# TensorE multiplies a constant with itself at 17 places in the first 40 microseconds of a four-layer block

## The chip, the core and the metric

The kernel runs on one core of a Trainium2 chip. The metric is the device time of one execution in microseconds. TensorE's clock has two levels, 1.2 and 2.4 GHz; the profile writes what was granted as a share of the higher one, so 0.50 is 1.2 GHz and 1.00 is 2.4 GHz.

## The reference

Eight tiles of 128 tokens by 256 features go through four residual layers:

```python
x = x + tanh(g_xattn[0]) * xattn0(layernorm(x), ctx)   # 16 heads, q/k RMS-normalised, biases, output projection
x = x + tanh(g_ffn[0])   * ffn0(layernorm(x))          # silu(gate) * up, 1024 wide
x = x + tanh(g_xattn[1]) * xattn1(layernorm(x), ctx, mask)   # one head, masked softmax
x = x + tanh(g_ffn[1])   * ffn1(layernorm(x))          # 16 blocks of 64, top 4 by a router, gelu
```

The context has 128 rows per tile, fewer than the 257 image rows that the first layer splits off, so only its image branch does anything. Everything is float32 with large score scales, so the kernel multiplies either in plain float32 or as two-part (high and low) products.

## The kernel before

The five engines run programs written out by hand. A table `ORDER` lists for each engine its steps, as `A.kv0 A.T0 A.kv1 ...`: a letter for the layer, a name for the step, a number for the tile. A step issues its instructions and waits on semaphores for what it needs. Each engine executes strictly in the order of its list, so a step that waits holds everything behind it on its engine.

The first layer is the part that matters here. For tile n, on TensorE: `A.kv` multiplies context by the k and v weights (two plain float32 products of 512 columns for tiles 0 and 1, six split products for the others) and adds a bias row; `A.T` transposes the normalised x, `A.q` makes q and adds its bias; `A.kT` and `A.qT` transpose k and q (eight float16 transposes each); `A.s` with numbers 2n and 2n+1 makes the scores of half of the heads; `A.mT` transposes the negated row maxima; `D.st` makes the scores again, transposed and with the maximum taken off; `D.pv` multiplies by v. `C.r` is a small setup product. Between them stand steps of the other engines: ScalarE squares, copies and splits (`A.aT`, `A.v`, `A.sq`, `A.qh`, `A.QT`, `A.mT`, and `W.h`, which makes the high parts of weights as these arrive); VectorE scales (`A.kn`, `A.qn`), copies (`A.KT`), takes row maxima (`A.m`, line 650, after which lines 658 and 660 make the two halves of the negated maxima `nm`), and makes low parts of weights (`W.l`); GpSimd takes powers (line 307) and low parts (line 304: `A.kl`, `A.ql`, `W.l`).

PSUM holds W[0], W[1], GG and DM of 1024 columns. In the first layer DM is first used by `D.st2`, well behind the places of the change. `ones1b`, a 128x128 bfloat16 tile of ones, is made by VectorE's first step `c_ones` and was used only in the third layer; the semaphore `ones_ready` counts the pieces of that step.

Of the kernel before, what the change touches and what calls it, by code (L numbers as in the profile page):

```python
# [14 lines left out]

ORDER = {
    "tensor": """
        A.kv0 A.T0 A.kv1 A.q0 A.T1 C.r0 A.q1 A.kT0 A.qT0 A.s0 A.s1 A.kT1 A.qT1 A.T2 A.mT0 A.kv2 A.q2 A.s2 D.st0 A.s3
        D.st1 A.T3 A.mT1 A.kT2 D.pv0 A.qT2 D.st2 A.kv3 A.s4 D.st3 D.oT0 A.q3 A.s5 D.pv1 D.aT0 A.T4 D.oT1 A.mT2 A.q4
        A.kv4 D.o0 D.aT1 A.kT3 D.st4 D.o1 A.qT3 D.st5 A.qT4 D.pv2 A.s6 F.T0 D.oT2 A.s7 D.aT2 A.kT4 D.o2 A.mT3 A.s8  # L20
        D.st6 F.u0 A.s9 D.st7 F.u1 A.mT4 A.T5 D.pv3 A.kv5 D.oT3 A.q5 D.aT3 F.u2 D.o3 F.u3 D.st8 A.qT5 A.kT5 F.u4
        A.s10 D.st9 F.u5 D.pv4 A.s11 F.u6 D.oT4 A.T6 F.d0 D.aT4 A.q6 D.o4 F.d1 A.mT5 F.T1 F.d2 A.kv6 D.st10 F.d3 F.d4
        F.d5 F.d6 D.st11 F.u7 A.qT6 F.u8 A.kT6 D.pv5 A.s12 F.d7 D.oT5 F.u9 A.s13 D.aT5 F.u10 D.o5 F.u11 A.T7 A.mT6
        F.d8 D.st12 A.q7 A.kv7 D.st13 L.T0 F.u12 F.u13 D.pv6 A.kT7 L.sc0 D.oT6 A.qT7 F.u14 D.aT6 A.s14 L.pT0 F.u15
        L.ro0 D.o6 A.s15 F.d9 F.d10 F.d11 A.mT7 F.d12 D.st14 F.T2 F.d13 F.d14 F.d15 D.st15 F.u16 D.pv7 F.u17 F.u18
        L.T1 F.u19 L.sc1 D.oT7 F.u20 D.aT7 F.u21 D.o7 F.u22 L.pT1 F.u23 F.d16 F.d17 F.d18 F.d19 L.ro1 F.d20 R.T0 F.T3
        F.d21 F.d22 F.d23 F.u24 F.u25 R.lg0 F.u26 F.u27 F.d24 F.u28 F.u29 F.d25 F.u30 F.u31 F.d26 F.d27 F.d28 R.pT0
        L.T2 F.d29 F.d30 F.d31 B.u0 B.u1 L.sc2 R.T1 B.u2 B.d0 B.d1 B.u3 B.d2 B.d3 R.lg1 L.pT2 B.d4 B.d5 L.ro2 R.pT1
        B.d6 B.d7 L.T3 B.u4 L.sc3 R.T2 B.u5 B.u6 B.d8 R.lg2 L.pT3 B.d9 B.u7 L.ro3 R.pT2 B.d10 B.d11 B.d12 B.d13 B.d14
        B.u8 R.T3 B.u9 B.d15 R.lg3 B.u10 B.u11 R.pT3 B.d16 B.u12 B.d17 B.d18 B.d19 B.u13 B.d20 B.d21 B.d22 B.d23  # L30
        B.u14 B.u15 B.d24 B.d25 B.d26 B.d27 B.d28 B.d29 B.d30 B.d31
    """,
    "vector": """
        C.w0 A.ln0 A.ln1 C.b0 C.n0 A.xn0 A.xn1 A.ln2 C.m0 A.xn2 A.kn0 C.v0 C.s0 A.ln3 A.ln4 A.qn0 C.o0 A.KT0 A.kn1
# [37 lines left out]
def build(nc, x_d, ctx_d, ctxT_d, mask_d, rows_d, brow_d, vb_d, wq_d, wkv_d, wo_d, wgu_d, wd_d, wr_d, w1_d, w2_d, out_d):  # L72
# [4 lines left out]
    P = 128  # L77
    NT = x_d.shape[0]
    D = x_d.shape[2]
# [16 lines left out]
    with ctx:  # L96
        def sb(name, shape, dt=f32):
            return ctx.enter_context(nc.sbuf_tensor(name, shape, dt))
# [24 lines left out]
        ones1, ones1b = sb("ones1", [1, P]), sb("ones1b", [P, P], bf16)  # L123
# [58 lines left out]
        def bank(name, cols=512):  # L182
            return ctx.enter_context(nc.psum_tensor(name, [P, cols], f32))
        W = [bank("W0", 1024), bank("W1", 1024)]
        GG, DM = bank("GG", 1024), bank("DM", 1024)
# [41 lines left out]
        def piece(i):  # L227
            _, kind, at = PIECES[i]
            return (*PART[kind], slice(at * 512, at * 512 + 512))
# [7 lines left out]
        def run(kind, steps):  # L237
            for word in ORDER[kind].split():
                name = word.rstrip("0123456789")
                steps[name](int(word[len(name):]))  # L240
# [59 lines left out]
        def _(pool):  # L300
# [8 lines left out]
            def c_first(_):  # L309
                POOL.memset(neg_half[:], -0.5).then_inc(S["consts"], 1)  # L310
                POOL.memset(ident[:], 0.0).then_inc(S["consts"], 1)
                pool.wait_ge(S["consts"], 2)
                POOL.affine_select(out=ident[:], in_=ident[:], compare_op=ALU.not_equal, fill=1.0, base=0,
                                   pattern=[[-1, P]], channel_multiplier=1).then_inc(S["ident_ready"], 1)

            def c_second(_):
                pool.wait_ge(S["ident_ready"], 1)
                POOL.tensor_copy(ident16[:], ident[:]).then_inc(S["id16_ready"], 1)
                for b in range(3):
                    POOL.memset(v_of(b)[:, :, HD:], 1.0).then_inc(S["vone_ready"], 1)  # L320
                POOL.memset(nm16[:], 0.0).then_inc(S["consts"], 1)
# [220 lines left out]
        def _(dve):  # L542
            V = nc.vector

            def c_ones(_):
                V.memset(ones2[:].bitcast(f32), 0.0).then_inc(S["ones_ready"], 1)
                V.memset(brow[:].bitcast(f32), 0.0).then_inc(S["ones_ready"], 1)
                V.memset(ones1[:], 1.0).then_inc(S["ones_ready"], 1)
                V.memset(ones1b[:], 1.0).then_inc(S["ones_ready"], 1)
                V.memset(vb_wide[:], 0.0).then_inc(S["ones_ready"], 1)  # L550
                dve.wait_ge(S["ones_ready"], 5)
                for r in (0, 32):
                    V.memset(ones2[r:r + 1, :].bitcast(f32), 1.0).then_inc(S["ones_ready"], 1)
# [260 lines left out]
            def b_x(n):  # L814
                t, j = n // 2, n % 2
                dve.wait_ge(S["bdn_part"], NC * t + NC)
                V.scalar_tensor_tensor(tile(n), BDN[:, j * D:(j + 1) * D], gate[:, 3:4], tile(n), ALU.mult, ALU.add).then_inc(S["x4_done"], 1)

            run("vector", {"C.w": c_ones, "C.b": c_bias, "C.v": c_vb, "C.s": c_sel, "C.n": c_norm, "C.m": c_mask, "C.g": c_gates, "C.o": c_out,
                           "A.ln": a_ln, "A.xn": a_xn, "A.kn": a_kn, "A.qn": a_qn, "A.KT": a_KT, "A.m": a_m, "D.rn": d_rn, "D.x": d_x1,  # L820
                           "F.st": f_st, "F.ln": f_ln, "F.xn": f_xn, "F.lo": f_lo, "F.g": f_g, "F.x": f_x2,
# [5 lines left out]
        def _(pe):  # L827
            TR = nc.tensor.transpose

            def MM(out, a, b, start, stop):  # L830
                return nc.tensor.matmul(out, a, b, start=start, stop=stop, skip_group_check=True)  # L831
# [12 lines left out]
            def transpose_pair(src, to):  # L844
# [2 lines left out]
                        ins = TR(to[:, kc * T2 + j * P:kc * T2 + (j + 1) * P], src[:, j * D + kc * P:j * D + (kc + 1) * P], ident[:])  # L847
                return ins

            def c_rows(_):  # L850
                pe.wait_ge(S["vb_ready"], 2)
                pe.wait_ge(S["wo_in"], 16)
                for kc in range(KC):
                    ins = MM(W[1][0:64, 0:D], vb_wide[:, kc * 64:(kc + 1) * 64], wo[:, kc * D:(kc + 1) * D], kc == 0, kc == KC - 1)
                ins.then_inc(S["vbo_ps"], 1)
                pe.wait_ge(S["ones_ready"], 7)
                pe.wait_ge(S["valid_ready"], 1)
                MM(W[1][:, 512:512 + NT], ones1[:], valid1[:], True, True).then_inc(S["vbo_ps"], 1)
# [233 lines left out]
            def b_d(k):  # L1092
# [7 lines left out]
                for j in range(2):  # L1100
# [2 lines left out]
                                   first=c == 0 and j == 0, last=c == NC - 1)  # L1103
                ins.then_inc(S["bdn_part"], 1)

            run("tensor", {"C.r": c_rows, "A.T": a_T, "A.kv": a_kv, "A.q": a_q, "A.kT": a_kT, "A.qT": a_qT, "A.s": a_s, "A.mT": a_mT,
                           "D.st": d_st, "D.pv": d_pv, "D.oT": d_oT, "D.aT": d_aT, "D.o": d_o, "F.T": f_T, "F.u": f_u, "F.d": f_d,
                           "L.T": l_T, "L.sc": l_sc, "L.pT": l_pT, "L.ro": l_ro, "R.T": r_T, "R.lg": r_lg, "R.pT": r_pT, "B.u": b_u, "B.d": b_d})

# [47 lines left out]
```

## Time and profile before

| what | value |
|---|---|
| three timed runs | 240.77, 241.60, 241.59 us, median 241.59 |
| the profiled execution | 240.86 us, of which the span 238.9 us |
| busy over the span | PE 90%, VectorE 64%, ScalarE 53%, GpSimd 47% |
| mean granted TensorE clock | 0.978 |

The 2 us outside the span are launch and end, and the change does not touch them. PE is the matmul side of TensorE, PEld its weight loads, DVE is VectorE, ACT ScalarE, POOL GpSimd. A row of the timeline has start in us, duration in us, engine, line, operation, tiles, sizes, count, and in brackets how long the engine had been idle and what ended that. In rows of merged instructions the duration runs from the first start to the last modelled end. A plain float32 product is recorded as two matmuls. In a table of stretches the columns are the stretch, its length, busy time and instructions of PE, PEld, DVE, ACT and POOL, the granted clock, the share of DMA engines busy, and GB/s.

### The profile page before, as it was taken

What the parts mean: (1) busy time and instruction counts of PE and PEld (TensorE: products, weight loads), DVE (VectorE), ACT (ScalarE), POOL (GpSimd) and SP (SyncE); (2) the same over time, 40 slices, a digit from 0 to 9 for tenths busy, and PEclk for the clock granted to TensorE, in tenths of its full rate; (3) what the DMA queues carried; (4) which work ended last, traced back from release to release, by engine and by line L of the source; (5) the groups of instructions that cost most, each with busy time, mean ns of one, the idle gap of its engine ahead of it and who ended that gap; (6) DMA issues with size and microseconds to landing.
All of it is one profiled execution on the core that took longest, in us unless ns stands there. A gap on an engine that the chain in (4) does not pass through costs nothing.

```text
span 238.9 us, 5503 instructions
## 1 busy us (share of the span) xinstructions
PE 216.2 (90%) x2118; PEld 192.9 (81%) x2118; DVE 152.8 (64%) x398; ACT 127.8 (53%) x274; POOL 112.3 (47%) x153
## 2 busy tenths in 40 slices
PE   0693586998899999999999999999999999999994
PEld 0262464786689898998898999999999999999994
DVE  3799949757976875299599557798443475732011
ACT  2268456777756668764762553424356739241530
POOL 7279937865507347662813231624325313532441
PEclk9999569999999999999999999999999999999999
DMA  6999700000000000000000000000000010001011
GB/s 167 386 408 378 292 3 1 4 0 3 3 0 3 0 4 1 3 3 0 3 0 0 3 3 3 0 3 0 3 0 0 3 44 4 0 14 33 0 47 44
DMA packets 6032, 11.13 MB, mean 47 GB/s; under 512 B 884, under 2 KB 3957, under 8 KB 6007
## 3 DMA queue, kind: packets, MB, share of 16 engines
q1 hardware_dynamic: 5568, 9.99, 11.3%
q10 hardware_dynamic: 438, 0.79, 1.3%
q8 instruction: 17, 0.28, 0.5%
q14 instruction: 9, 0.07, 0.1%
HBM read 9.73 MB, written 1.05 MB: 45 GB/s over the span
## 4 chain that ended last, share of the span: by engine, by line
PE 71%; DVE 13%; issue 5%; DMA 4%; POOL 3%; SPq 2%; ACT 2%; DVEq 0%; ACTq 0%; POOLq 0%
PE W L831 35%; PE GG L831 17%; PE DM L831 12%; DMA wgu_raw<-in_wgu 4%; DVE mx L650 2%; PE DM L847 1%; PE W L968 1%; DVE nm L660 1%; PE W L908 1%; PE W L974 1%; PE W L847 1%; DVE nm L658 1%; PE W L901 1%; DVE KT L644 1%; DVE lgv L798 1%
## 5 line engine op out<-in xcount | busy, mean ns | idle before, releaser
L304 POOL TENSOR_TENSOR h_lo<-hf,h_hi 128x256 fp32r<-128x256 f32 x32 | 23.5, 743 | 47.0 <-ACT h_hi L410 47.0
L831 PE MATMUL GG<-fT_hi,wgu_hi 128*128 128x256 f32 x128 | 37.8, 296 | 0.3 <-DVE hf L713 0.3
L831 PE MATMUL GG<-fT_lo,wgu_hi 128*128 128x256 f32 x128 | 36.0, 281 | 0.0
L831 PE MATMUL GG<-fT_hi,wgu_lo 128*128 128x256 f32 x128 | 35.9, 280 | 0.0
L304 POOL TENSOR_TENSOR hb_lo<-hb,hb_hi 128x512 fp32r<-128x512 f32 x16 | 20.6, 1292 | 28.5 <-ACT hb L534 28.3
L831 PEld LDWEIGHTS GG<-fT_hi,wgu_hi 128*128 128x128 f32 x128 | 24.1, 188 | 1.4 <-DVE hf L713 0.5
L831 PEld LDWEIGHTS GG<-fT_lo,wgu_hi 128*128 128x128 f32 x128 | 24.1, 189 | 0.0
L831 PEld LDWEIGHTS GG<-fT_hi,wgu_lo 128*128 128x128 f32 x128 | 24.1, 189 | 0.0
L501 ACT ACTIVATE hf<-GG 128x256 f32<-128x256 f32 x32 | 12.2, 385 | 20.7 <-PE GG L831 20.5
L711 DVE SCALAR_TENSOR_TENSOR hf<-hf,GG 128x256 f32<-128x256 f32 x32 | 13.3, 417 | 14.4 <-ACT hf L501 14.4
L831 PE MATMUL W<-bT_hi,w_hi 128*128 128x256 f32 x64 | 20.1, 315 | 0.0
L831 PE MATMUL DM<-wd_hi,h_hi 128*128 128x256 f32 x64 | 19.0, 297 | 0.0
L831 PE MATMUL W<-w_hi,hb_hi 128*128 128x256 f32 x64 | 19.0, 296 | 0.0
L481 ACT ACTIVATE PT<-W,sc_exp 128x1024 f32<-128x1024 f32 x14 | 15.6, 1117 | 5.4 <-PE W L831 5.4
L532 ACT ACTIVATE hb_hi<-W 128x512 fp32r<-128x512 f32 x16 | 9.6, 597 | 16.5 <-PE W L831 16.3
L831 PE MATMUL W<-bT_lo,w_hi 128*128 128x256 f32 x64 | 17.9, 280 | 0.0
L831 PE MATMUL DM<-wd_lo,h_hi 128*128 128x256 f32 x64 | 17.9, 279 | 0.0
L831 PE MATMUL W<-w_hi,hb_lo 128*128 128x256 f32 x64 | 17.9, 279 | 0.0
L831 PE MATMUL W<-bT_hi,w_lo 128*128 128x256 f32 x64 | 17.9, 279 | 0.0
L831 PE MATMUL W<-w_lo,hb_hi 128*128 128x256 f32 x64 | 17.9, 279 | 0.0
L831 PE MATMUL DM<-wd_hi,h_lo 128*128 128x256 f32 x64 | 17.8, 279 | 0.0
L410 ACT ACTIVATE h_hi<-hf 128x256 fp32r<-128x256 f32 x32 | 13.2, 415 | 8.4 <-PE DM L831 4.9
(251 smaller groups left out, 656.5 us busy)
## 6 DMA issues: line engine op xcount, KB each, us to landing
wgu_raw<-in_wgu SPq DMA_DIRECT2D x4, 512.0 KB, 11.0
w_raw<-in_w SPq DMA_DIRECT2D x4, 512.0 KB, 9.3
wd_raw<-in_wd SPq DMA_DIRECT2D x2, 512.0 KB, 12.2
cs<-in_ctx SPq DMA_DIRECT2D x1, 1024.0 KB, 15.8
out_x<-xs SPq DMA_DIRECT2D x8, 128.0 KB, 1.8
xs<-in_x SPq DMA_DIRECT2D x1, 768.0 KB, 8.1
csT<-in_ctxT SPq DMA_DIRECT2D x1, 768.0 KB, 8.9
wkv_raw<-in_wkv ACTq DMA_DIRECT2D x1, 512.0 KB, 6.8
```

The lines of the kernel that those rows point to most:

```text
L304: POOL.tensor_tensor(out, full, hi, ALU.subtract).then_inc(S[s], 1)
L410: nc.scalar.activation(out, in_, ACT.Copy).then_inc(S[s], 1)
L481: nc.scalar.activation(PT[h][:], DW(n)[:], ACT.Exp, scale=sc_exp[:]).then_inc(S["PT_done"], 1)
L501: nc.scalar.activation(ring(hf, k), G[k % 2][:, 0:T2], ACT.Tanh, scale=0.5).then_inc(S["th_done"], 1)
L532: nc.scalar.activation(wide(hb_hi, m), BG[m % 2], ACT.Gelu).then_inc(S["bh_hi"], 1)
L644: V.tensor_copy(half(KT, n, 1024), AW(n)[:, 0:512].bitcast(f16)).then_inc(S["KT_done"], 1)
L650: V.tensor_reduce(o, AW(n)[:].rearrange("p (r i k) -> p r i k", r=2, k=P), AX.X, ALU.max).then_inc(S["max_done"], 1)
L658: V.tensor_scalar(neg[:, :, 0:8], m, -1.0, None, ALU.mult).then_inc(S["nm_hi"], 1)
L660: V.scalar_tensor_tensor(neg[:, :, 8:16], m, -1.0, neg[:, :, 0:8], ALU.mult, ALU.subtract).then_inc(S["nm_done"], 1)
L711: V.scalar_tensor_tensor(ring(hf, k), ring(hf, k), 1.0, G[k % 2][:, 0:T2], ALU.add, ALU.mult).then_inc(S["uu_done"], 1)
L831: return nc.tensor.matmul(out, a, b, start=start, stop=stop, skip_group_check=True)
L847: ins = TR(to[:, kc * T2 + j * P:kc * T2 + (j + 1) * P], src[:, j * D + kc * P:j * D + (kc + 1) * P], ident[:])
```

## The change

A step `Z.w` is added to TensorE. It multiplies `ones1b` by itself, 128 columns, into the first quarter of DM, with no accumulation, and nobody reads the result:

```diff
@@ the list of TensorE, its start @@
-        A.kv0 A.T0 A.kv1 A.q0 A.T1 C.r0 A.q1 A.kT0 A.qT0 A.s0 A.s1 A.kT1 A.qT1 A.T2 A.mT0 A.kv2 A.q2 A.s2 D.st0 A.s3
+        Z.w0 A.kv0 Z.w1 Z.w2 Z.w3 A.T0 A.kv1 A.q0 A.T1 Z.w4 C.r0 A.q1 A.kT0 Z.w5 Z.w6 Z.w7 A.qT0 Z.w8 Z.w9 Z.w10
+        Z.w11 A.s0 Z.w12 Z.w13 Z.w14 A.s1 A.kT1 A.qT1 A.T2 A.mT0 A.kv2 A.q2 A.s2 D.st0 Z.w15 A.s3 D.st1 Z.w16 A.T3
...
             def c_ones(_):
+                V.memset(ones1b[:], 1.0).then_inc(S["ones_ready"], 1)
                 V.memset(ones2[:].bitcast(f32), 0.0).then_inc(S["ones_ready"], 1)
                 V.memset(brow[:].bitcast(f32), 0.0).then_inc(S["ones_ready"], 1)
                 V.memset(ones1[:], 1.0).then_inc(S["ones_ready"], 1)
-                V.memset(ones1b[:], 1.0).then_inc(S["ones_ready"], 1)
                 V.memset(vb_wide[:], 0.0).then_inc(S["ones_ready"], 1)
...
+            def z_warm(n):
+                if n == 0:
+                    pe.wait_ge(S["ones_ready"], 1)
+                for _ in range(64 if n == 0 else 8):
+                    MM(DM[:, 0:P], ones1b[:], ones1b[:], True, True)
```

`Z.w0` has 64 products and waits for the first memset; `Z.w1` to `Z.w16` have 8 each and wait for nothing. That is 192 products, and each loads its weights as well. All other steps keep their order on every engine.

At the start of VectorE's program, the six memsets before:

```order
L546 MEMSET ones 128x128
L547 MEMSET brow 128x768
L548 MEMSET ones 1x128
L549 MEMSET ones1b 128x128
L550 MEMSET vb_wide 128x128
L553 MEMSET ones 1x128 x2
```

and now (`ones` is the name under which `ones2` and `ones1` both appear):

```order
L547 MEMSET ones1b 128x128
L548 MEMSET ones 128x128
L549 MEMSET brow 128x768
L550 MEMSET ones 1x128
L551 MEMSET vb_wide 128x128
L554 MEMSET ones 1x128 x2
```

The tile of ones is now the first thing made, and the others follow one place later.

On TensorE, from the transposes of tile 0 to the transposes of q of tile 1 (`A.kT0` to `A.qT1`), before:

```order
L901 MATMUL W<-ident,k 128x128 x8
L908 MATMUL W<-ident,q 128x128 x8
L831 MATMUL W<-KT,QT 128x128 x16
L901 MATMUL GG<-ident,k 128x128 x8
L908 MATMUL GG<-ident,q 128x128 x8
L866 MATMUL W<-ident,xn_a 128x128 x2
L930 MATMUL W<-ident,nm 128x128
L831 MATMUL W<-wkv_hi,c_hi 128x512
```

and now, up to the same product of tile 2 (`A.kv2`):

```order
L908 MATMUL W<-ident,k 128x128 x8
L832 MATMUL DM<-ones1b 128x128 x24
L915 MATMUL W<-ident,q 128x128 x8
L832 MATMUL DM<-ones1b 128x128 x32
L832 MATMUL W<-KT,QT 128x128 x8
L832 MATMUL DM<-ones1b 128x128 x24
L832 MATMUL W<-KT,QT 128x128 x8
L908 MATMUL GG<-ident,k 128x128 x8
L915 MATMUL GG<-ident,q 128x128 x8
L873 MATMUL W<-ident,xn_a 128x128 x2
L937 MATMUL W<-ident,nm 128x128
L832 MATMUL W<-wkv_hi,c_hi 128x512
```

Three groups of 24, 32 and 24 products stand ahead of `A.qT0`, `A.s0` and `A.s1`; from there to `A.kv2` nothing is added. Of the other groups 64 stand at the very start, 24 ahead of `A.T0`, 8 ahead of `C.r0`, 8 ahead of `A.s3` and 8 ahead of `A.T3`.

## Rows read from the trace of the kernel before

**Rows 1.** The page's part 2: granted clock in 40 slices of 6 us.
```profile
PEclk9999569999999999999999999999999999999999
```

**Rows 2.** Busy time and clock of five stretches; PE stands first, the clock third from last.
```profile
18.80:23.70 4.90, 1.60 (x24) 1.10 (x24) 4.76 (x10) 3.92 (x8) 4.65 (x6) 1.00 1.07 369
...
25.70:29.60 3.90, 2.11 (x15) 1.26 (x12) 3.83 (x5) 0.60 (x3) 3.68 (x4) 0.50 0.65 259
29.60:34.00 4.40, 4.35 (x12) 3.56 (x12) 2.19 (x6) 2.20 (x6) 0.64 (x1) 0.50 0.01 4
...
36.90:39.50 2.60, 0.55 (x9) 0.21 (x3) 2.53 (x4) 1.68 (x3) 2.36 (x3) 1.00 0.01 3
...
64.00:235.70 171.70, 170.88 (x1661) 160.74 (x1661) 102.91 (x286) 89.63 (x194) 70.59 (x83) 1.00 0.02 6
```

**Rows 3.** The same view in a tenth of a microsecond, where the clock falls.
```profile
23.70:23.80 0.10, 0.00 (x0) 0.00 (x0) 0.10 (x1) 0.10 (x1) 0.10 (x2) 0.68 1.28 475
```

**Rows 4.** The chain that ended last, in order of time: start, duration, what.
```profile
6.06 9.51 DMA wgu_raw<-in_wgu
...
27.71 1.20 DVE nm L660
...
29.28 0.29 ACT mT L410
```

**Rows 5.** Timeline of PE, the first layer's tiles 0 to 3.
```profile
8.08 3.75 PE L831 MATMUL W<-wkv_raw,csT 128*128 128x512 f32 x4 [8.08 <-DMA wkv_raw<-in_wkv]
...
12.40 2.43 PE L831 MATMUL GG<-wkv_raw,csT 128*128 128x512 f32 x4
...
18.77 0.61 PE L901 MATMUL W<-ident,k 128*128 128x128 f16 x8
20.88 0.62 PE L908 MATMUL W<-ident,q 128*128 128x128 f16 x8 [1.50 <-POOL q L304]
22.77 0.40 PE L831 MATMUL W<-KT,QT 64*128 64x128 f16 x8 [1.27 <-ACT QT L410]
24.48 0.61 PE L831 MATMUL W<-KT,QT 64*128 64x128 f16 x8 [1.32 <-DVE mx L650]
...
29.65 0.77 PE L831 MATMUL W<-wkv_hi,c_hi 128*128 128x512 f32 x1 [0.41 <-ACT mT L410]
...
34.34 0.40 PE L831 MATMUL GG<-KT,QT 64*128 64x128 f16 x8
...
36.06 0.40 PE L831 MATMUL GG<-KT,QT 64*128 64x128 f16 x8 [0.88 <-DVE mx L650]
...
38.06 0.41 PE L866 MATMUL GG<-ident,xn_a 128*128 128x128 f32 x2 [1.03 <-DVE mx L650]
...
42.23 0.51 PE L831 MATMUL GG<-wkv_hi,c_hi 128*128 128x512 f32 x1
...
43.94 0.40 PE L831 MATMUL W<-KT,QT 64*128 64x128 f16 x8
...
45.21 1.03 PE L831 MATMUL GG<-wq,aT 128*128 128x256 f32 x4
...
46.29 0.40 PE L831 MATMUL W<-KT,QT 64*128 64x128 f16 x8
```

**Rows 6.** The tile q: ns of one instruction, least, median and most.
```profile
L908 PE MATMUL W<-ident,q x8: 219/219/229, 20.9 to 21.3; 128*128 128x128 f16 x8
...
L908 PE MATMUL GG<-ident,q x8: 287/314/314, 26.5 to 27.2; 128*128 128x128 f16 x8
```

**Rows 7.** Timeline of DVE: the first memset and two row maxima.
```profile
0.81 0.17 DVE L546 MEMSET ones<- 128x128 f32 x1 [0.81 <-PEq L1145]
...
23.20 1.23 DVE L650 TENSOR_REDUCE mx<-W 128x8 f32<-128x1024 f32 x1
...
34.78 1.23 DVE L650 TENSOR_REDUCE mx<-GG 128x8 f32<-128x1024 f32 x1 [2.82 <-PE GG L831]
```

**Rows 8.** Timeline of POOL beside the negated maxima.
```profile
26.38 1.26 POOL L304 TENSOR_TENSOR wgu_lo<-wgu_raw,wgu_hi 128x512 fp32r<-128x512 f32 x1
27.61 1.26 POOL L304 TENSOR_TENSOR wd_lo<-wd_raw,wd_hi 128x512 fp32r<-128x512 f32 x1
```

More of the change, by code:

```diff
@@ L17 @@
     "tensor": """
-        A.kv0 A.T0 A.kv1 A.q0 A.T1 C.r0 A.q1 A.kT0 A.qT0 A.s0 A.s1 A.kT1 A.qT1 A.T2 A.mT0 A.kv2 A.q2 A.s2 D.st0 A.s3
[L19 to L31, printed above, removed]
+        Z.w0 A.kv0 Z.w1 Z.w2 Z.w3 A.T0 A.kv1 A.q0 A.T1 Z.w4 C.r0 A.q1 A.kT0 Z.w5 Z.w6 Z.w7 A.qT0 Z.w8 Z.w9 Z.w10
@@ new lines @@
+        Z.w11 A.s0 Z.w12 Z.w13 Z.w14 A.s1 A.kT1 A.qT1 A.T2 A.mT0 A.kv2 A.q2 A.s2 D.st0 Z.w15 A.s3 D.st1 Z.w16 A.T3
+        A.mT1 A.kT2 D.pv0 A.qT2 D.st2 A.kv3 A.s4 D.st3 D.oT0 A.q3 A.s5 D.pv1 D.aT0 A.T4 D.oT1 A.mT2 A.q4 A.kv4 D.o0
+        D.aT1 A.kT3 D.st4 D.o1 A.qT3 D.st5 A.qT4 D.pv2 A.s6 F.T0 D.oT2 A.s7 D.aT2 A.kT4 D.o2 A.mT3 A.s8 D.st6 F.u0
+        A.s9 D.st7 F.u1 A.mT4 A.T5 D.pv3 A.kv5 D.oT3 A.q5 D.aT3 F.u2 D.o3 F.u3 D.st8 A.qT5 A.kT5 F.u4 A.s10 D.st9
+        F.u5 D.pv4 A.s11 F.u6 D.oT4 A.T6 F.d0 D.aT4 A.q6 D.o4 F.d1 A.mT5 F.T1 F.d2 A.kv6 D.st10 F.d3 F.d4 F.d5 F.d6
@@ new lines @@
+        D.st11 F.u7 A.qT6 F.u8 A.kT6 D.pv5 A.s12 F.d7 D.oT5 F.u9 A.s13 D.aT5 F.u10 D.o5 F.u11 A.T7 A.mT6 F.d8 D.st12
+        A.q7 A.kv7 D.st13 L.T0 F.u12 F.u13 D.pv6 A.kT7 L.sc0 D.oT6 A.qT7 F.u14 D.aT6 A.s14 L.pT0 F.u15 L.ro0 D.o6
+        A.s15 F.d9 F.d10 F.d11 A.mT7 F.d12 D.st14 F.T2 F.d13 F.d14 F.d15 D.st15 F.u16 D.pv7 F.u17 F.u18 L.T1 F.u19
+        L.sc1 D.oT7 F.u20 D.aT7 F.u21 D.o7 F.u22 L.pT1 F.u23 F.d16 F.d17 F.d18 F.d19 L.ro1 F.d20 R.T0 F.T3 F.d21
+        F.d22 F.d23 F.u24 F.u25 R.lg0 F.u26 F.u27 F.d24 F.u28 F.u29 F.d25 F.u30 F.u31 F.d26 F.d27 F.d28 R.pT0 L.T2
@@ L32 @@
+        F.d29 F.d30 F.d31 B.u0 B.u1 L.sc2 R.T1 B.u2 B.d0 B.d1 B.u3 B.d2 B.d3 R.lg1 L.pT2 B.d4 B.d5 L.ro2 R.pT1 B.d6
+        B.d7 L.T3 B.u4 L.sc3 R.T2 B.u5 B.u6 B.d8 R.lg2 L.pT3 B.d9 B.u7 L.ro3 R.pT2 B.d10 B.d11 B.d12 B.d13 B.d14 B.u8
+        R.T3 B.u9 B.d15 R.lg3 B.u10 B.u11 R.pT3 B.d16 B.u12 B.d17 B.d18 B.d19 B.u13 B.d20 B.d21 B.d22 B.d23 B.u14
+        B.u15 B.d24 B.d25 B.d26 B.d27 B.d28 B.d29 B.d30 B.d31
     """,
@@ L1104, in b_d @@
                 ins.then_inc(S["bdn_part"], 1)
-            run("tensor", {"C.r": c_rows, "A.T": a_T, "A.kv": a_kv, "A.q": a_q, "A.kT": a_kT, "A.qT": a_qT, "A.s": a_s, "A.mT": a_mT,
+            run("tensor", {"Z.w": z_warm, "C.r": c_rows, "A.T": a_T, "A.kv": a_kv, "A.q": a_q, "A.kT": a_kT, "A.qT": a_qT, "A.s": a_s, "A.mT": a_mT,
                            "D.st": d_st, "D.pv": d_pv, "D.oT": d_oT, "D.aT": d_aT, "D.o": d_o, "F.T": f_T, "F.u": f_u, "F.d": f_d,
```

## The prediction

> **What bounds the kernel now.** I began with the page's slices. The granted clock is full in all of them but two, between 24 and 36 us [rows 1]. The table of stretches puts numbers on that: from 64.0 us to 235.7 us PE is busy 170.88 of 171.70 us, so whatever TensorE gains ahead of that point ends the program earlier, if it survives until then; ahead of it TensorE is often idle and waits for the other engines, as in 18.8 to 23.7 us, where it works 1.60 of 4.90 us while DVE works 4.76 [rows 2]. After that thin stretch the clock falls to 0.50, within the tenth that begins at 23.70 us [rows 3], and it is back to full when `A.s2` starts at 34.34 us (its eight products take 0.40 us, those of `A.s1` at the low clock 0.61) [rows 5]. In between, 29.6 to 34.0 us, PE is busy 4.35 of 4.40 us at 0.50 [rows 2]: `A.kv2` and `A.q2` stand there back to back, DVE waits 2.82 us for `A.s2` behind them [rows 7], and that is the place where the low clock costs time. The first microseconds are at the low clock too, although the field shows 1.00 there: the four records of `A.kv0` take 3.75 us, the same four of `A.kv1` 2.43 us [rows 5].
>
> The chain of waits then tells what releases what. It does not pass through TensorE at all before 28.9 us. It goes by the load of the first up-projection weights, which lands at 6.06 + 9.51 = 15.57 us and holds ScalarE's list, and later by DVE's `nm` steps up to 27.71 + 1.20 = 28.91 us, then the transpose `A.mT0`, ScalarE's copy at 29.28, and `A.kv2` [rows 4, 5]. So there are two sections: before 28.9 us TensorE has slack, after it TensorE's speed is the path.
>
> **The change, part by part.** *The memset moved to the front* costs nothing: it has the time of its neighbour, 0.17 us, at 0.81 us [rows 7], and what it displaces is needed by `A.kv0`, which can't start before its weights at 8.08 us [rows 5]. *The pace of the added products:* no 128-column bfloat16 product is in the trace, but the float16 transposes have its shape with a weight load each. At full clock eight take 0.62 us with 0.22 for a single one, so (0.62 - 0.22) / 7 = 0.057 us each; at half, from first to last start 0.7 us over seven, 0.10 us each [rows 5, 6]. Eight are 0.45 us at full clock.
>
> *`Z.w0`:* from about 1.0 us, 64 products at the low pace end at 1.0 + 6.4 = 7.4 us or earlier if the clock rises, ahead of 8.08 us. Nothing is delayed. `A.kv0` then probably runs at full clock and ends some 3.75 - 2.43 = 1.3 us earlier or a little more. That gain I put at zero: `A.q0` and everything of tile 0 behind it wait for ScalarE, whose list stands at the weight split until the load lands at 15.57 us [rows 4]. Cover gone, it would be worth those 1.3 us. `Z.w1` to `Z.w4` lie in the time so freed.
>
> *`Z.w5` to `Z.w7`*, 24 products, 1.36 us, in an idle time of 1.50 us ahead of `A.qT0`: they fit. *`Z.w8` to `Z.w11`*, 32 products, 1.81 us, in an idle time of 1.27 us: they don't. The last start of `A.qT0` is near 21.3, so `A.s0` goes at 21.34 + 1.81 = 23.15 us rather than 22.77 [rows 5], 0.38 us late. DVE took up `A.m0` at 23.20 us, just when `A.s0` was done [rows 7], so it goes late as well, to 23.6. *`Z.w12` to `Z.w14`*, 1.36 us, start behind `A.s0` and end near 24.7, while `A.s1` has to wait for `A.m0` until 24.8 anyway, 0.3 us late, of which its 0.40 instead of 0.61 us give most back. What of the delay reaches the path? Nothing or up to 0.4 us. Both `nm` steps end when a POOL instruction ends (27.64 and 28.87 us, [rows 8]; the second `nm` at 28.91, [rows 4]), and each lasts over 1 us for 16 elements: they seem to wait for POOL rather than for their data. POOL's list does not depend on `A.s0`, so a DVE 0.4 us late still finishes with it. I take 0, and 0.4 as the bound. `Z.w15` and `Z.w16`, 0.45 us each, lie in idle times of 0.88 and 1.03 us ahead of `A.s3` and `A.T3` [rows 5] and cost nothing.
>
> *The clock.* If the added work keeps it full, `A.kv2` and `A.q2` run like tile 3: from the first product of `A.kv3` at 42.23 to `A.s4` at 43.94 is 1.71 us, from `A.q3` at 45.21 to `A.s5` at 46.29 is 1.08 us, together 2.79 us. Before, it was 34.34 - 29.65 = 4.69 us [rows 5]. The difference is 1.9 us. The single transpose and the fetch of its result add perhaps 0.1 (one transposed product is 0.314 against 0.219 us, [rows 6]). DVE then gets `A.s2` 2.0 us earlier; it had waited 2.82 us there, and so has room. What is late next? ScalarE's copy `A.QT1` and the maxima, powers and low parts of tiles 2 and 3, all of which begin behind `A.kv2` and `A.q2` and move with them. No load is left to hold anyone, DMA is at 0.01 in that stretch [rows 2]. Behind 64 us PE is solid. I take the whole 2.0 us, with 1.5 as the lower bound for small new waits and 2.8 as the upper one, DVE's whole wait.
>
> Against the profiled execution this is 240.86 - 2.0 + 0.0 = 238.9 us. The runs shown are two near 240.8 and two (the profiled one counted among the first) near 241.6; the mean of the four is 241.2, and a median of some runs can land at either. I forecast 241.2 - 2.0 = 239.2 us.
>
> **Does the clock stay up?** This is the open point, since between `A.s1` and `A.kv2` nothing is added. There TensorE has `A.kT1`, `A.qT1`, `A.T2` and `A.mT0`: 2.11 us busy of 3.90 at half clock, thus some 1.2 of 3.9 at full [rows 2]. The stretch in front of the fall before was 1.60 of 4.90, about as thin. For holding: behind the fall's stretch lay another thin piece, while here solid work stands on both sides; and 36.9 to 39.5 us, 0.55 of 2.60, was thinner and the clock held [rows 2]. I hold full clock a little likelier.
>
> The Trainium skill, "TensorE: Matmul & The Clock Gate", section "A second HAM failure mode: psum-queue depth-cycling", says that small idle times between groups of products can make the clock oscillate. The trace agrees, its longest idle time before the fall being 1.50 us. By that rule the uncovered piece is the risk, which is the second case below. The same page, section "Back-to-back issue gap", gives about 81 ns per product of 128 columns with its weight load. The trace differs, 57 ns; by 81 the groups ahead of `A.qT0`, `A.s0` and `A.s1` would last 1.9, 2.6 and 1.9 us, and the forecast would be about 1 us worse.
>
> **The rivals.**
> 1. *The clock falls again inside or behind the uncovered piece.* For: its thinness. Then `A.kv2` and `A.q2` run partly at the low clock: if it falls halfway through, 1 of the 2.0 us is left, and if it falls ahead of 29.6 us, nothing or 0.4 us of loss. Time 239.2 + 1.2 to 241.6, middle 240.6 us.
> 2. *The change doesn't do what it says:* products of ones don't keep the clock up, or it falls at the same moment as before. For: nothing in the trace shows such products. Against: real products of the same shape count plainly, the clock rose during `A.kv0`/`A.kv1`. Result 241.2 plus the delay of 0 to 0.4: 241.4 us.
> 3. *Slower: the low stretch is only moved later.* If the clock falls at about 31 us and stays low over the loose stretch 34 to 39.5 us, the solid work from 39.5 us on begins at half speed. Before, 4.4 us of solid work were at the low clock; here up to 3 us from 31 to 34, 1.4 us of small groups, and up to 3 us behind 39.5 us, each microsecond at the low clock costing half of itself: (3 + 1.4 + 3 - 4.4) / 2 = 1.5 us more, plus 0.4 of delay, 243.1 us. It decides from about 5 us of path work at low clock upward. Against: the solid `A.kv2` and `A.q2` were enough for the clock to rise before.
> 4. *The products are slower to issue than the transposes* (instruction supply at the start, or 81 ns instead of 57): the three groups then reach past `A.m0`, and the path pays 0.5 to 1.5 us of the 2.0: 240.2 us.
> 5. *More than 2.0 us:* tile 0 isn't held by the load but by `A.kv0`, and the 1.3 us of the start come on top: 237.9 us.
>
> **How the numbers follow.** Forecast 0.50 (239.2, own range 238.6 to 239.9); rival 1 0.20; rival 2 0.09; rival 3 0.06; rival 4 0.10; rival 5 0.05. A measurement of this kernel can tell about 0.5%, 1.2 us, from no change, so faster means below 240.0. Faster: all of the forecast, all of rival 5, a quarter of rival 1, half of rival 4: 0.50 + 0.05 + 0.05 + 0.05 = 0.65. Slower: rival 3 and a little of rival 2: 0.07. Same: 0.28. The range leaves out rivals 5 and 3 and the upper edge of 1 and 2: 238.3 to 241.4 us.
>
> **What would show it.** In the profile after: the granted clock without the two low slices; `A.kv2` to `A.s2` in 2.8 us; `nm` of tile 0 ending near 28.9 us as before although `A.s0` starts near 23.15; the added products 0.057 us apart; `A.kv0` in 2.4 us with no effect on the load-bound work near 15.6 us; the start of the solid stretch 2 us earlier. The forecast is wrong if the clock falls between 27 and 31 us, if the `nm` steps end later than 29.3, or if the 2.0 us shrink again between 40 and 64 us, where DVE and POOL are at times waited for.

## The result and the profile after

| | before | after |
|---|---|---|
| median of 18 runs each | 241.71 us (240.69 to 243.87) | 240.50 us (240.17 to 241.79) |
| ratio | | 0.9945, 95% interval 0.9919 to 0.9971 |
| profiled execution | 240.86 us, span 238.9 | 240.37 us, span 238.5 |
| mean granted clock of it | 0.978 | 0.993 |

The change gains 0.55%, 1.2 us by the medians, and only 0.5 us between the two profiled executions. The forecast was 239.2 us with a range of 238.3 to 241.4: the measured median lies in the range, 1.3 us above the forecast.

The page of the kernel after, its row of granted clocks in slices of 6 us, answers to [rows 1]:

```profile
PEclk9999997999999999999999999999999999999999
```

One slice is below 9 instead of two, and it stands later. The table of stretches of the kernel after (stretch, length, busy time of PE, PEld, DVE, ACT and POOL, clock, DMA) answers to [rows 2]:

```profile
18.80:23.70 4.90, 4.73 (x85) 4.35 (x83) 4.33 (x10) 3.92 (x9) 4.73 (x6) 1.00 1.08 372
25.60:29.40 3.80, 1.24 (x14) 0.71 (x11) 3.73 (x5) 0.47 (x3) 3.67 (x4) 1.00 0.70 275
29.40:32.10 2.70, 2.61 (x12) 2.10 (x12) 2.29 (x6) 1.96 (x6) 0.28 (x1) 1.00 0.04 15
34.80:38.40 3.60, 1.88 (x33) 1.40 (x35) 3.39 (x7) 2.32 (x6) 2.98 (x4) 1.00 0.01 2
38.40:41.90 3.50, 3.50 (x57) 2.73 (x46) 3.05 (x7) 1.55 (x3) 3.10 (x4) 0.51 0.02 5
```

The stretch in front of the old fall is now 4.73 of 4.90 us busy, the clock stays full through it, through the uncovered piece (1.24 of 3.80) and through `A.kv2` and `A.q2` (29.4 to 32.1). It falls at 38.4 us, behind the loose stretch from 34.8 us (1.88 of 3.60), and the 3.5 us at the low clock are 3.50 us of solid work. The timeline of PE of the kernel after, which answers to [rows 5], tells the same:

```profile
1.04 5.29 PE L832 MATMUL DM<-ones1b 128*128 128x128 bf16 x64 [1.04 <-DVE ones1b L547]
7.95 1.95 PE L832 MATMUL W<-wkv_raw,csT 128*128 128x512 f32 x4 [1.63 <-DMA wkv_raw<-in_wkv]
...
20.70 0.62 PE L915 MATMUL W<-ident,q 128*128 128x128 f16 x8 [0.17 <-POOL q L305]
21.15 1.95 PE L832 MATMUL DM<-ones1b 128*128 128x128 bf16 x32
23.04 0.40 PE L832 MATMUL W<-KT,QT 64*128 64x128 f16 x8
23.37 1.51 PE L832 MATMUL DM<-ones1b 128*128 128x128 bf16 x24
...
28.85 0.23 PE L937 MATMUL W<-ident,nm 128*128 128x128 f16 x1 [1.64 <-DVE nm L661]
29.49 0.47 PE L832 MATMUL W<-wkv_hi,c_hi 128*128 128x512 f32 x1 [0.41 <-ACT mT L411]
...
32.15 0.40 PE L832 MATMUL GG<-KT,QT 64*128 64x128 f16 x8
...
37.51 0.23 PE L937 MATMUL GG<-ident,nm 128*128 128x128 f16 x1 [0.92 <-DVE nm L661]
...
38.12 1.68 PE L832 MATMUL W<-PT,v_aug 128*32 128x128 f32 x32
...
43.45 0.40 PE L832 MATMUL W<-KT,QT 64*128 64x128 f16 x8
```

`A.s2` starts at 32.15 us, where it started at 34.34 before. `A.s4` starts at 43.45, where it started at 43.94, so of 2.19 us 1.7 were given back between the two steps. About 1.5 of these are the price of the 3.4 us at the low clock: the same way from `A.s2` to `A.s4` takes 11.30 us here and 9.83 us (32.23 to 42.06) in the kernel cover below, in which the clock stays full. The other 0.2 us are new waits, as the way took 9.60 us before. From there to the end little changes, 238.5 against 238.9 us of span.

### The profile page after: what moved, and what is told of

It is laid out like the page before. It is cut to its first block, busy times and chain, and to the rows that moved or that the text cites. A ratio compares the mean times of both kernels' runs of the same rounds, so it can differ in the third digit from the quotient of the medians.

```text
span 238.5 us, 5887 instructions
## 1 busy us (share of the span) xinstructions
PE 224.6 (94%) x2310; PEld 202.8 (85%) x2310; DVE 152.3 (64%) x398; ACT 128.0 (54%) x274; POOL 112.7 (47%) x153
## 4 chain that ended last, share of the span: by engine, by line
PE 71%; DVE 10%; POOL 5%; issue 4%; DMA 4%; SPq 2%; ACT 2%; DVEq 0%; POOLq 0%; ACTq 0%
PE W L832 34%; PE GG L832 17%; PE DM L832 13%; DMA wgu_raw<-in_wgu 4%; DVE mx L651 2%; PE W L915 1%; PE DM L848 1%; POOL rms L308 1%; PE W L975 1%; POOL q L305 1%; DVE nm L659 1%; POOL k L305 1%; PE W L981 1%; PE W L848 1%; PE W L908 1%
```

## The experiments

Every run lists its mean granted clock, and the times go by it. The kernel before ran 81 times beside the experiments: 25 runs at 0.958 or 0.965 (medians of the groups 243.5 to 243.7 us), 39 at 0.972 (241.8 to 241.9), 17 at 0.978 or 0.979 (240.6 to 241.1). The profiled execution of before is one of the last and best kind. The changed kernel ran 30 times in all: 22 at 0.992 or 0.993 (medians 240.2 to 240.4 us), 8 at 0.986 (241.2 to 241.6). So one and the same program has low stretches of different total length from run to run, and a run with more of them takes longer.

### Cover the two thin stretches: cover

```diff
-        ... A.s1 A.kT1 A.qT1 A.T2 A.mT0 ... D.st1 Z.w16 A.T3 A.mT1 ...
+        ... A.s1 A.kT1 Z.w20 A.qT1 A.T2 Z.w21 Z.w22 Z.w23 A.mT0 ... D.st1 Z.w16 Z.w24 A.T3 Z.w25 Z.w26 A.mT1 ...
```

> All of the change, and seven more groups of 8 in the idle time that was left open: one ahead of A.qT1, three ahead of A.mT0, one more ahead of A.T3, two ahead of A.mT1. Theory (a thin stretch makes the clock fall, the stretch 35 to 37.5 us lets it fall near 38.4 and costs half of 3.4 us): no low stretch between 10 and 230 us, mean clock 0.998 or more, 1.5 us less than the changed kernel: ratio to before 0.988 (0.985 to 0.991), about 238.9 us. Rival A (the clock falls whatever stands there): ratio 0.9945, the low stretch stays. Rival B (the added products hold up A.mT0 and A.mT1): clock full but the start of A.kT2 late by 0.5 us or more, ratio 0.992 to 0.997.

Measured: 239.20 us (238.86 to 239.41), ratio 0.986 (0.982 to 0.990), and all six runs at a mean clock of 0.999 or 1.000. The table of stretches of cover:

```profile
25.60:29.50 3.90, 3.10 (x48) 2.61 (x45) 3.83 (x5) 0.56 (x3) 3.75 (x4) 1.00 0.69 273
34.80:38.40 3.60, 3.21 (x57) 2.73 (x55) 3.43 (x6) 2.31 (x6) 3.07 (x4) 1.00 0.03 7
38.40:41.90 3.50, 3.50 (x63) 2.77 (x55) 3.12 (x8) 2.56 (x5) 3.01 (x3) 1.00 0.00 0
```

The last row is the place that ran at 0.51 in the kernel after. The transposes of maxima were not held up: in the timeline of cover the two start within 0.1 us of those of the kernel after (28.85 and 37.51), and `A.s2` and `A.s4`, the ends of the way compared above, stand in the same view:

```profile
28.94 0.23 PE L936 MATMUL W<-ident,nm 128*128 128x128 f16 x1 [0.30 <-DVE nm L660]
...
32.23 0.40 PE L831 MATMUL GG<-KT,QT 64*128 64x128 f16 x8
...
37.61 0.23 PE L936 MATMUL GG<-ident,nm 128*128 128x128 f16 x1
...
42.06 0.40 PE L831 MATMUL W<-KT,QT 64*128 64x128 f16 x8
```

The theory holds, both rivals fall. Against the profiled execution of before, of the kind with the shortest low stretches, the span shrinks by 1.9 us (238.9 to 237.0): that is what the full clock is worth, and it took seven groups more than the change has.

### Cover the later one alone: cover_late

It is cover without `Z.w20` to `Z.w23`.

> The change and only the three later groups of cover (one more ahead of A.T3, two ahead of A.mT1); the stretch from A.s1 to A.kv2 stays open as in the change. It tells which thin stretch cost the changed kernel its 1.3 us. Theory (the stretch behind A.s3 is the one, the stretch behind A.s1 holds): nearly all runs with mean clock 0.998 or more, ratio to before 0.987, equal to cover. Rival (my first rival of the prediction: the open stretch behind A.s1 also lets the clock fall in part of the runs): a third or more of the runs at mean clock 0.993 or less and 1 to 1.7 us longer, ratio 0.990 to 0.994.

Measured: 240.34 us, ratio 0.9919 (0.9883 to 0.9954). Of 12 runs 2 are at 0.998 or more (238.9 us), 8 at 0.992 or 0.993, 2 at 0.986. The rival holds. Cover has only `Z.w20` to `Z.w23` more and its clock fell in none of 6 runs, so it is the uncovered stretch behind `A.s1` that lets it fall in 10 of 12. In this kernel's table of stretches the fall lies within the second row, and the third is the work that pays:

```profile
25.60:29.30 3.70, 1.07 (x11) 0.71 (x12) 3.63 (x5) 0.37 (x3) 3.50 (x4) 1.00 0.71 280
30.70:30.80 0.10, 0.10 (x3) 0.06 (x2) 0.05 (x1) 0.00 (x0) 0.00 (x0) 0.82 0.00 0
30.80:34.10 3.30, 3.30 (x29) 2.59 (x29) 1.17 (x4) 1.53 (x6) 1.77 (x5) 0.50 0.00 0
```

So both thin stretches have to be covered, and the profile of the kernel after, in which the first one held, showed only one of two places. The mean clock doesn't tell them apart: this execution and the one above are both at 0.993, with the low stretch in different places. The second profile of the changed kernel shows the other place.

### The change once more: after_again

> The changed kernel itself, once more beside the others on this chip, for how often its clock falls. Expected: most runs at mean clock 0.993 and 240.3 us, the rest at 0.986 and 241 to 242 us; ratio to before 0.9945 (0.991 to 0.998).

Measured: 240.25 us (240.03 to 241.81), ratio 0.9939 (0.9907 to 0.9971), 9 runs at 0.992 or 0.993 and 3 at 0.986. Its profiled execution is one of the three. Its table of stretches and its timeline have `A.kv2` at the low clock (0.77 us for the first product, 0.47 in the profile above):

```profile
28.70:35.40 6.70, 6.14 (x31) 4.73 (x33) 3.21 (x9) 3.00 (x9) 2.23 (x6) 0.50 0.03 12
```

```profile
29.55 0.77 PE L832 MATMUL W<-wkv_hi,c_hi 128*128 128x512 f32 x1 [0.41 <-ACT mT L411]
...
34.51 0.61 PE L832 MATMUL GG<-KT,QT 64*128 64x128 f16 x8
```

`A.s2` starts at 34.51 us, later than before the change. Here the clock fell in the uncovered piece, and against the profiled execution of before (240.86 us) everything that the change was worth is gone, 241.33 us.

### Fewer groups at the end: no_late

It is the change without `Z.w15` and `Z.w16`.

> The change without its last two groups (Z.w15 ahead of A.s3, Z.w16 ahead of A.T3). Theory: the stretch 32 to 38 us becomes thinner, the clock falls there at least as often as in the changed kernel and sometimes for longer; ratio to before 0.9945 to 0.999. Rival (these two groups do nothing, or their removal lets real work start earlier): same as the changed kernel or 0.2 us better, 0.9935 to 0.9945.

Measured: 241.67 us, ratio 0.9961 (0.9926 to 0.9996). 4 of 12 runs are at 0.993 (240.3 us), 6 at 0.986, 2 lower, against 22 of 30 at 0.992 or 0.993 for the change. Its profiled execution, the slowest of the 12, has the clock low twice, around `A.kv2` and again from 38.8 us:

```profile
28.60:35.30 6.70, 6.09 (x31) 4.66 (x32) 3.21 (x9) 3.00 (x9) 2.26 (x6) 0.50 0.03 10
35.40:38.70 3.30, 1.63 (x36) 1.02 (x32) 3.23 (x6) 2.93 (x4) 2.30 (x4) 1.00 0.01 2
38.80:45.50 6.70, 5.68 (x68) 4.51 (x68) 4.84 (x10) 2.85 (x6) 5.83 (x7) 0.50 0.01 4
```

That points to the 16 products doing their part, and no more: the intervals of the two ratios overlap, and only the shares of the clocks differ, in 12 runs.

### The start: only_w0, no_w0 and no_start

only_w0 is the change without `Z.w1` to `Z.w16`, no_w0 without `Z.w0`, no_start without `Z.w0` to `Z.w4`.

> Only the 64 products at the start are kept, none of the 16 groups behind them. Theory (the gain is the full clock under A.kv2 and A.q2, kept by the groups ahead of A.qT0, A.s0 and A.s1): the clock falls near 23 us as before and the low stretch covers A.kv2, so the ratio to before is 1.000 (0.997 to 1.003), about 241.5 us; A.kv0 takes 2.0 us instead of 3.75 without effect on the end. Rival (the early start at full clock gains by itself): 0.995, 240.5 us.

Measured: 241.81 us, ratio 0.9988 (0.9949 to 1.0026), with the mean clocks of the kernel before, 0.958 to 0.979. At equal clock its runs take what those of before take (240.6 to 240.9 us at 0.978 or 0.979, a median of 241.8 at 0.972). The start by itself is worth nothing that can be measured, though the rival's 0.995 stands just inside the interval.

> The 64 products at the start are left out, the 16 groups stay. Theory: TensorE's first work is not on the path before the load lands at 15.5 us, so the time is that of the changed kernel, ratio to before 0.9945 (0.992 to 0.997), about 240.5 us. Rival (the start matters): 1 us or more worse than the changed kernel, ratio 0.999.

Measured: 243.03 us (242.08 to 244.25), ratio 1.0023 (0.9989 to 1.0056), 2.5 us above the changed kernel. The rival holds, with more than it asked for, and the theory falls. The timeline of PE tells why:

```profile
7.74 3.75 PE L831 MATMUL W<-wkv_raw,csT 128*128 128x512 f32 x4 [7.74 <-DMA wkv_raw<-in_wkv]
10.51 1.20 PE L831 MATMUL W<-brow,ones 128*128 128x256 f32 x1
11.51 2.52 PE L831 MATMUL DM<-ones1b 128*128 128x128 bf16 x24
13.86 0.39 PE L872 MATMUL W<-ident,xn_a 128*128 128x128 f32 x2
...
31.75 0.29 PE L936 MATMUL W<-ident,nm 128*128 128x128 f16 x1 [0.96 <-DVE nm L660]
```

Without `Z.w0` the real work of `A.kv0` takes its old 3.75 us, and the groups `Z.w1` to `Z.w3` behind it run at the low clock, 2.52 us instead of 1.51. `A.T0` could have gone at about 11.6 us: VectorE starts its input at 11.02, and in only_w0 `A.T0` follows such a start by 0.56 us. It comes at 13.86, and `A.mT0` at 31.75 instead of 28.9 us; a part of that last delay is the clock, which has fallen again by then in this execution (0.986). At equal clock, 0.992 or 0.993, the loss is 2.0 us (medians 242.3 against 240.3). So the slack that TensorE has at the start is short: of 2.3 us of delay at `A.T0` most is paid. `Z.w0` makes the room for `Z.w1` to `Z.w3`, and no run here shows a gain from either.

> The change without Z.w0 to Z.w4: nothing added ahead of A.kT0, the groups from Z.w5 on stay. Theory (after no_w0 the start is understood so: Z.w1 to Z.w3 at the low clock hold up A.T0 by 2 us, and that was the loss; Z.w0 and Z.w1 to Z.w4 together are worth nothing because the load holds tile 0): same as the changed kernel, ratio to before 0.9945 (0.992 to 0.997), mean clock 0.993 or 0.986 as there. Rival (full clock from the first real product is worth something by itself): 0.5 us or more above the changed kernel, ratio 0.997 to 1.000.

Measured: 241.20 us (240.09 to 241.93), ratio 0.9949 (0.9915 to 0.9983), against 0.9945 and 0.9939 for the change. Its 5 runs at 0.993 take 240.3 us, as the change's do: at equal clock the start is worth nothing. Its profiled execution, at 0.993, has its low stretch within `A.kv2` and `A.q2`, as cover_late has. 7 of its 12 runs are at 0.986, against 8 of 30; whether the start makes the better kind of run more frequent, 12 runs don't settle.

### The delay ahead of A.s0: cover_short and cover_double

cover_short is cover without `Z.w10` and `Z.w11`, cover_double has four more groups ahead of `A.s0`.

> Cover without Z.w10 and Z.w11, so that the group ahead of A.s0 has 16 products (0.9 us) and ends before A.s0 is released. Theory (the 0.38 us by which A.s0 is late never reaches the path, since the nm steps wait for GpSimd): A.s0 0.3 us earlier, A.mT0 at the same time within 0.1 us, ratio to before 0.986 as cover. Rival (the delay is on the path): 0.3 us faster than cover, 0.9845.

Measured: 239.34 us (238.67 to 240.13), ratio 0.987 (0.9823 to 0.9918), no different from cover. From `A.qT0` to `A.s0` it has 1.87 us (20.65 to 22.52), where cover has 2.34 (20.77 to 23.11), and from `A.qT0` to `A.mT0` 8.08 against 8.17 us. Of 0.47 us of delay 0.09 arrive.

> Cover with eight groups instead of four ahead of A.s0, 64 products, 3.6 us: A.s0 some 1.8 us later than in cover. It measures how much delay the wait for GpSimd hides. Theory (the nm steps wait for GpSimd until 28.9 us, so the first 0.4 us are free and up to about 1 us more is; behind that the delay shows): A.mT0 0.5 to 1.0 us later than in cover, not 1.8; ratio 0.988 to 0.990. Rival (no slack: every added 0.1 us of TensorE ahead of A.s0 is paid): 1.8 us, ratio 0.9935.

Measured: 240.52 us (240.15 to 240.62), ratio 0.9949 (0.9925 to 0.9974), 1.3 us more than cover for 1.8 us of products, with the clock full in all 12 runs. The theory's time and its 0.5 to 1.0 us at `A.mT0` are missed (1.55 us measured), and the rival's ratio of 0.9935 lies in the interval. But the path is not the rival's. The timeline of DVE in cover_double:

```profile
25.33 1.23 DVE L651 TENSOR_REDUCE mx<-W 128x8 f32<-128x1024 f32 x1 [2.22 <-PE W L832]
26.47 1.15 DVE L694 TENSOR_TENSOR wgu_lo<-wgu_raw,wgu_hi 128x512 fp32r<-128x512 f32 x1
27.55 1.21 DVE L651 TENSOR_REDUCE mx<-W 128x8 f32<-128x1024 f32 x1
28.79 0.17 DVE L659 TENSOR_SCALAR nm<-mx 128x16 f16<-128x16 f32 x1
29.00 0.17 DVE L661 SCALAR_TENSOR_TENSOR nm<-mx,nm 128x16 f16<-128x16 f32 x1
```

The first maxima are 1.78 us late, but the `nm` steps end at 29.17 against 28.88 us in cover, so 1.5 of 1.8 us are absorbed. Then TensorE comes late itself: `A.T2` waits for the second maxima, and behind it stand the 24 products that are `Z.w21` to `Z.w23` in cover, from 29.15 us; `A.mT0` starts at 30.49, in cover at 28.94. Products that filled idle time in cover fill none here.

### The wait of the nm steps: nm_free_before, nm_free and best

nm_free_before is the kernel before with this change on GpSimd; nm_free is the same on cover, without `Z.w21` to `Z.w23`:

```diff
-        ... A.kl1 A.ql1 W.l0 W.l1 A.ln3 A.cl4 ...
+        ... A.kl1 A.ql1 A.ln3 W.l0 W.l1 A.cl4 ...
...
+                if i == 0:
+                    pool.wait_ge(S["nm_done"], 1)
```

best has no such wait; there `W.l0` and `W.l1` stand behind `A.ln6`.

> The kernel before, nothing added on TensorE; only GpSimd's first two W.l steps wait for the negated maxima of tile 0, with A.ln3 ahead of them. Theory (the nm steps wait for GpSimd whatever the clock): nm steps 0.2 to 0.4 us, A.mT0 2 us earlier than before, and since A.kv2 is then reached earlier the end comes about 1 us earlier: ratio 0.994 to 0.997. Rival (the gain seen in nm_free came from the added products alone): ratio 1.000.

Measured: 240.30 us (239.62 to 241.08), ratio 0.9942 (0.9917 to 0.9967): as much as the whole change under study, with nothing added on TensorE. A part of the gain comes with the clock: none of its 12 runs is below 0.971, where 7 of the 29 of before beside it are at 0.965 or 0.958. At 0.978 or 0.979 it is 1.0 us faster (239.9 against 240.8 us, medians), at 0.971 or 0.972 0.7 us. The first of the two `nm` steps in the kernel before (the second stands in [rows 4]), and both in nm_free_before:

```profile
26.57 1.10 DVE L658 TENSOR_SCALAR nm<-mx 128x16 f16<-128x16 f32 x1
```

```profile
26.27 0.17 DVE L660 TENSOR_SCALAR nm<-mx 128x16 f16<-128x16 f32 x1
26.48 0.17 DVE L662 SCALAR_TENSOR_TENSOR nm<-mx,nm 128x16 f16<-128x16 f32 x1
```

They take 0.17 us each instead of 1.10 and 1.20: the rest had been waiting for GpSimd. The Trainium skill, "SBUF — State Buffer", section "SBUF: two separate sides", has some VectorE instructions share a pair of ports with GpSimd, which the first to start holds for its whole instruction while the other is blocked. The rows agree: before, the two steps end at 27.67 and 28.90 us, each 0.03 us behind the end of a GpSimd instruction (27.64 and 28.87).

> Cover with GpSimd's first two W.l steps held until the negated maxima of tile 0 are made (a wait for nm_done 1, and A.ln3 ahead of them), and without the three groups ahead of A.mT0, whose place that is. Theory (the nm steps of 1.1 and 1.2 us are VectorE waiting for GpSimd's instructions to end): the two nm steps take 0.2 to 0.4 us each, A.mT0 starts near 27.2 instead of 28.9 us, and the end comes 1.3 to 1.7 us earlier than cover: ratio to before 0.980, 237.6 us. Rival A (these steps are slow by themselves there): nm unchanged, ratio 0.986. Rival B (the moved W.l steps collide with other work later): part of the gain lost, 0.983 to 0.986.

Measured: 238.24 us (237.79 to 238.44), ratio 0.9821 (0.9776 to 0.9866), 1.0 us below cover, where 1.3 to 1.7 were expected. `A.mT0` is 2.3 us earlier (26.64 against 28.94, 0.5 of it from an earlier start, `A.qT0` at 20.28 against 20.77), and the rival of the collision took part of that back. In nm_free's timeline of DVE three steps are long that take 0.67, 0.68 and 0.40 us in cover:

```profile
27.00 1.38 DVE L695 TENSOR_TENSOR wd_lo<-wd_raw,wd_hi 128x512 fp32r<-128x512 f32 x1
28.30 1.76 DVE L695 TENSOR_TENSOR wgu_lo<-wgu_raw,wgu_hi 128x512 fp32r<-128x512 f32 x1
29.99 0.82 DVE L626 TENSOR_SCALAR xn_a<-xs,var_a,rstd_a 128x256 f32<-128x256 f32 x1
```

> As nm_free, but the two W.l steps of GpSimd stand behind A.ln6, where they don't meet VectorE's W.l2, W.l3 and A.xn3. Theory (nm_free gave back 1.3 us because these three VectorE steps took 1.38, 1.76 and 0.82 us instead of 0.68, 0.68 and 0.40): they are short again, A.kT2 starts another 0.8 to 1.3 us earlier, ratio 0.977, 237.0 us. Rival (the steps collide with A.xn5, A.xn6 and the low parts of tile 2 instead, or the thinner stretch lets the clock fall): 0.981 to 0.986.

Measured: 237.59 us (237.35 to 237.66), ratio 0.9832 (0.9800 to 0.9864), beside other runs of before than nm_free. The three steps take 0.68, 0.69 and 0.41 us again, and `A.kT2` starts at 35.83 instead of 36.45 us. By the medians best is 0.65 us below nm_free, and its slowest run is below the fastest of nm_free, though the two ratios to before (0.9832 and 0.9821) don't tell them apart. The expected 237.0 us and 0.977 are missed, and the ratio lies where the rival put it. Two long steps are left in its timeline of DVE, each beside a low part on GpSimd; they are not new, as cover has the same two at 1.19 and 1.49 us:

```profile
34.31 1.19 DVE L658 TENSOR_SCALAR nm<-mx 128x16 f16<-128x16 f32 x1
...
37.50 1.48 DVE L624 TENSOR_SCALAR xn_a<-xs,var_a,rstd_a 128x256 f32<-128x256 f32 x1
```

What they cost was not tested. Best is the fastest kernel of this document, by 4.2 us against before and by 2.7 to 2.9 against the change.

## Why the prediction was right or wrong

**What bounds the kernel: right, with a limit that the prediction did not give.** TensorE's speed counts behind 28.9 us, and being faster ahead of it is worth nothing: only_w0 has `A.kv0` in 1.96 us instead of 3.75 for nothing, and no_start shows the same from the other side. But the slack there is short: no_w0 delays `A.T0` by about 2.3 us and pays 2.0 us, cover_double delays `A.s0` by 1.8 us and pays 1.3 us.

**Cost of the added products: right.** `Z.w0` ran from 1.04 to 6.33 us, before 7.95; 32 products took 1.89 us from start to start of what follows (1.81 predicted); `A.s0` came at 23.04 (23.15) and the first maxima at 23.48 (23.6). `A.kv0` took 1.95 us, less than the 2.4 us expected, since the 2.43 us of `A.kv1` before still held some work at the low clock (1.88 us in the kernel after). `Z.w1` to `Z.w3` are free only because `Z.w0` is there, as "in the time so freed" said.

**The 0.38 us ahead of A.s0 at zero: right, and for the reason given.** `A.mT0` started at 28.85 (28.95 before), cover_short brings it 0.09 us forward, and the `nm` steps shrink to 0.17 us once GpSimd is out of the way.

**The gain of a full clock: right, in kind and in size.** From `A.kv2` to `A.s2` it is 2.66 us (2.79 predicted, 4.69 before). Cover, in which the clock stays full, has a profiled execution of 238.96 us, where the prediction's sum from the profiled execution of before gave 240.86 - 2.0 = 238.9. That cover's median also is the 239.2 us of the forecast is partly luck: the forecast started from a mean of 241.2 us, and before's median is 241.7 to 242.0.

**"I hold full clock a little likelier": wrong.** This is the step that failed, and the forecast rested on it. It looked only at the uncovered piece ahead of `A.kv2`, and took the stretch 36.9 to 39.5 us, thinner still, as evidence that such a stretch holds. Of 30 runs of the change none kept the clock full: 22 have the mean clock of the profiled execution with its one low stretch of 3.4 us, and 8 a lower one. The two places are those of the first and the third rival: behind `A.s1` (after_again; in kernels near the change also cover_late and no_start) or behind `A.s3` (the kernel after). How the 30 runs divide between them is open, as only two were profiled. The time lies in the stated range because the range took in the first rival, and close to that rival's 240.6 us (240.5 measured). That is partly luck, since the profile of after shows the mechanism that was priced in the third. That one was over-priced: its low stretch covered 3.4 us of work rather than 7.4, and it came after the 2.0 us had been gained, not in their place.

**A hint that was passed over.** The four times of before, two near 240.8 and two near 241.6, were averaged as if they scattered. By the runs beside the experiments they are two kinds of run, with low stretches of different length, and a third kind at 243.6 us had not appeared. From the single profile of before, the fall at 23.7 us looked like a fixed property of the program; in only_w0, with the same steps behind `A.kv0`, it came at 21.7 us and the low stretches were longer (mean clock 0.958).

**Second, fourth and fifth rival: fall.** Products of ones kept the clock full in cover, they came 56 ns apart ((1.95 - 0.22) / 31 us for the 32 ahead of `A.s0`), and the start brought nothing on top.

## What to carry to other kernels

Filling TensorE's idle time pays only for solid work that is on the path, and in full only when every thin stretch ahead of such work is filled: one that is left open can give back much or all of what the others gained. Read the mean granted clock of many runs before trusting one profile of it. A filler should end before its successor is released, counted at the clock that it will really run at, unless a later step waits for something else anyway. The rows around it may hold a cheaper gain: here two VectorE steps that waited for GpSimd were worth as much as the whole change.

## What the runs showed of the hardware

The clock fell at 38.4 us behind a stretch that was 1.88 of 3.60 us busy (kernel after), while 1.24 of 3.80 held in the same execution and 1.07 of 3.70 in cover_late was followed by a fall at 30.7. How thin the stretch is doesn't decide alone, and identical programs differ from run to run. Products of a constant with itself keep the clock up: the six runs of cover are at 0.999 and 1.000. They also raise it: the records of the first products of `Z.w0` take 0.31 us each and those of the last 0.22, and `A.kv0` behind them takes 1.95 us instead of 3.75. And a product of ones costs what a real one of its shape does, 56 ns for 128 columns with its weight load at full clock, against 57 ns of the float16 transposes. A VectorE step of 16 elements that takes 0.17 us took 1.10 and 1.19 us beside GpSimd's low parts.
